# A small weight product moved behind the first two projections, and its bias load moved to a later semaphore

## The chip, the cores and the metric

The kernel runs on all 8 cores of one Trainium2 chip. Each core handles 4 of the 32 batches, and nothing is exchanged between cores. The time of a run is the device time of the slowest core, in microseconds (us).

## The reference, cut to what matters

Four residual layers follow one another: a linear cross attention, a low-rank mixture, a softmax attention with 32 heads, and a quantised feed-forward layer. Only the first one is touched:

```python
x = x + _L0_xattn_ref(_layernorm(x), ctx, ctx, Wq, Wk, Wv, Wo, bo, g)
# inside, for each batch b and each of 8 heads:
qh = softmax(Wq @ q, axis=-2) * SCALE
kh = softmax(Wk @ k, axis=-1)
vh = Wv @ v
context = einsum('bhdn,bhen->bhde', kh, vh)
out = einsum('bhde,bhdn->bhen', context, qh)
out = einsum('bcn,oc->bon', out, Wo) + bo[None, :, None]
```

## The kernel before

The kernel never forms `vh`. It multiplies `Wv` and `Wo` once, per head, into a small table `wvo` (step `value_output` on TensorE, then `scale_value_output` on ScalarE), and uses it in step `mix` after the context of keys and inputs is known.

Each engine runs a list of steps written out by hand: `PE_ORDER`, `ACT_ORDER`, `POOL_ORDER`, `DVE_ORDER`. A step named `project:n.j` is quarter j of batch n. An engine never runs a step before the one listed ahead of it; steps on different engines are tied by counting semaphores.

The steps around the change, for batch 0:

- SyncE issues the loads in a fixed order: the first 128 rows of x, context batch 0 (`cn`), a small weight vector, `wv_raw`, `wo_raw`, the bias `bo`, the rest of x, context batch 1, and so on. `wv_raw` and `wo_raw` lie in the buffer `kexp[1]`, which batch 1's exponentials overwrite later.
- VectorE normalises x (L1126), splits it and the weights into a high and a low part (`weights_low`, L1159; `first_stack_low`, L1133). GpSimd makes the low part of the context (`stack_c_low`, L997). ScalarE makes the high parts (`stack_c`, L698; `stack_x`, L691).
- TensorE: `value_output` (L428, 8 products of 64x64 in 16 instructions, into the banks `gmp` and `op`), then `project:0.0` to `project:0.3`. Each projection is two matmuls for the queries (L378, L379) and two for the keys (L386, L387), each of 512 columns. `project:0.2` waits until `subtract_q:0.0` has emptied the query bank and `exp_k:0.0` the key bank. `transpose_k:0.0` (L407) waits for all four `exp_k:0.j`.
- VectorE takes the maximum of queries and keys (`max_q`, L1164; `max_k`, L1170) and subtracts (`subtract_q`, L1178), in the order `max_q:0.0 max_k:0.0 subtract_q:0.0 max_q:0.1 max_k:0.1 subtract_q:0.1 max_k:0.2 normalise:1 sum_q:0.0 max_k:0.3`.
- ScalarE exponentiates: `exp_k` (L746) needs the `max_k` of the same quarter, `exp_q` (L752) needs `subtract_q`. `scale_value_output` is four instructions (L726) between `exp_k:0.0` and `exp_k:0.1`.

The bias is read by `store_output` (L772), late in the batch. Before the change its load counts on the semaphore `wvo_in`, on which `value_output` waits for all three loads.

Of the kernel before, what the change touches and what calls it, by code (L numbers as in the profile page):

```python
# [53 lines left out]


PE_ORDER = """
    value_output project:0.0 project:0.1 project:0.2 project:0.3 transpose_k:0.0 project:1.0 transpose_k:0.1
    transpose_k:0.2 project:1.1 context:0.0 context:0.1 project:1.2 transpose_k:0.3 project:1.3 transpose_q:0.0
    project:2.0 context:0.2 transpose_k:1.0 transpose_q:0.1 context:0.3 transpose_k:1.1 transpose_q:0.2
    project:2.1 transpose_q:0.3 mix:0 transpose_k:1.2 context:1.0 project:2.2 context:1.1 transpose_k:1.3  # L60
# [13 lines left out]
    attend:1  # L74
"""
ACT_ORDER = """
    stack_c:0 stack_x:0 stack_c:1 stack_x:1 context_high:0 exp_k:0.0 scale_value_output exp_k:0.1 exp_q:0.0
    exp_q:0.1 exp_k:0.2 stack_c:2 exp_k:0.3 copy_k:0.0 exp_q:0.2 copy_k:0.1 stack_x:2 exp_q:0.3 context_high:1
    store_context:0 copy_k:0.2 exp_k:1.0 exp_q:1.0 exp_k:1.1 copy_k:0.3 exp_k:1.2 exp_q:1.1 stack_c:3 copy_q:0.0
    exp_k:1.3 exp_q:1.2 copy_k:1.0 copy_q:0.1 copy_g:0 copy_q:0.2 copy_k:1.1 exp_k:2.0 copy_q:0.3 stack_x:3  # L80
    copy_k:1.2 exp_k:2.1 exp_q:1.3 copy_k:1.3 context_high:2 exp_q:2.0 exp_k:2.2 exp_q:2.1 store_context:1
# [86 lines left out]
def at_least(engine, sem, value):  # L168

    if not (isinstance(value, int) and value <= 0):  # L170
        engine.wait_ge(sem, value)
# [47 lines left out]
def decoder(nc, S, const, memory, dram, out):  # L219

    ident, consts = const
    x, ctx, ctx_t, wq_d, wk_d, wv_d, wo_d, bo_d, g_d, in_d, out_d, br_d, w_d, qk_d, f1_wq, f1_sc = dram
# [21 lines left out]
    with st:  # L244
# [10 lines left out]
        wv_raw = kexp[1][:, 0, 0:HC * L0_DH].rearrange("p (c e) -> p c e", c=HC)  # L255
        wo_raw = kexp[1][:, 1, 0:HC * L0_DH].rearrange("p (c e) -> p c e", c=HC)

        def rows(s):
            return slice(s * SEQ, s * SEQ + SEQ)
# [32 lines left out]
        @block.sync  # L292
        def _(sp):
            sp.dma_start(xres[:, 0:1, :], x[0:P, :].rearrange(
                "(t p) n -> p t n", p=P)).then_inc(S["x_first"], 16)

            def load_c(n):
                at_least(sp, S["c_stacked"], n - 1)
                sp.dma_start(cn[rows(n % 2), :], ctx[n * SEQ:(n + 1) * SEQ, :]).then_inc(S[f"c_in{n % 2}"], 16)

            def load_ct(n):
                at_least(sp, S["ct_split"], n - 1)
                sp.dma_start(cT[n % 2][:], ctx_t[n, :, :].rearrange("p (c t) -> p c t", c=HC)).then_inc(
                    S[f"ct_in{n % 2}"], 16)

            def load_context_weights(group):

                at_least(sp, S["ckv_low"], group - RAW_STAGES + 1)
                sp.dma_start(raw_kv[group % RAW_STAGES][:], w_d[group, :, 0:KV_COLS]).then_inc(
                    S[f"kv_in{group % RAW_STAGES}"], 16)  # L310

            def load_f1(c):
                integers, scales = f1_loaded[c]
                for dst, src in ((integers.bitcast(INT32), f1_wq), (scales, f1_sc)):
                    sp.dma_start(dst, src[:, c * HIDDEN:(c + 1) * HIDDEN]).then_inc(S[f"u_in{c}"], 16)

            load_c(0)
            sp.dma_start(qk_w[:], qk_d).then_inc(S["qk_in"], 16)
            for dst, src in ((wv_raw, wv_d), (wo_raw, wo_d), (bo[:], bo_d)):
                sp.dma_start(dst, src).then_inc(S["wvo_in"], 16)  # L320
            sp.dma_start(xres[:, 1:HP, :], x[P:HP * P, :].rearrange(
                "(t p) n -> p t n", p=P)).then_inc(S["x_rest"], 16)
            for n in range(HB - 2):
                load_c(n + 1)
                load_ct(n)
            load_c(HB - 1)
            for dst, src in ((w_in[:], in_d), (w_out[:], out_d), (g[:], g_d), (br[:], br_d)):
                sp.dma_start(dst, src).then_inc(S["f_in"], 16)
            for group in range(RAW_STAGES):
                load_context_weights(group)  # L330
            load_ct(HB - 2)
            load_ct(HB - 1)
            load_context_weights(RAW_STAGES)

            sp.wait_ge(S["o_stored"], HB)
            for s in range(2):
                sp.wait_ge(S[f"ct_stored{s}"], 16 * HP)
            for h in range(2):
                load_kq(sp, S, raw_kq, w_d, 0, h)
            for group in range(RAW_STAGES + 1, L1_KV):  # L340
                load_context_weights(group)

            sp.wait_ge(S["ystats_ready"], HP)
            for h in range(2):
                load_o(sp, S, raw_wo, w_d, 0, h)
            for group in range(1, L1_KV + 1):
                if group < L1_KV:
                    for h in range(2):
                        sp.wait_ge(S["kq_low"], PIECES * (group - 1) + (h + 1) * PIECES // 2)
                        load_kq(sp, S, raw_kq, w_d, group, h)  # L350
                if group >= 2:
                    for h in range(2):
                        sp.wait_ge(S["wo_low"], PIECES * (group - 2) + (h + 1) * PIECES // 2)
                        load_o(sp, S, raw_wo, w_d, group - 1, h)
                        if group == L1_KV and h == 0:

                            sp.wait_ge(S["kq_low"], PIECES * L1_KV)
                            for c in range(HC - 1):
                                load_f1(c)
            sp.wait_ge(S["wo_low"], PIECES * (L1_KV - 1) + PIECES // 2)  # L360
            load_f1(HC - 1)
            for k in range(HP):
                sp.wait_ge(S["out_ready"], k + 1)
                sp.dma_start(out[k * P:(k + 1) * P, :], pair_of(xres, k)).then_inc(S["stored"], 16)
            sp.wait_ge(S["stored"], 16 * HP)

        @block.tensor
        def _(pe):
# [53 lines left out]

            def value_output():

                pe.wait_ge(S["wvo_in"], 48)
                for r, bank in ((0, gmp), (1, op0)):
                    for c in range(HC):
                        last = nc.tensor.matmul(bank[0:SEQ, c * L0_DH:(c + 1) * L0_DH], wv_raw[rows(r), c, :],  # L428
                                                wo_raw[rows(r), c, :], start=True, stop=True)
                last.then_inc(S["wvo_done"], 1)  # L430
# [45 lines left out]
            def router_and_low(p):  # L476

                if p == 0:
                    pe.wait_ge(S["f_in"], 64)
                pe.wait_ge(S["yt_copied"], p + 1)  # L480
                for c in range(HC):
                    mm = nc.tensor.matmul(chain_bank[p][:, 0:NR], yT[:, c * P:(c + 1) * P], w_in[:, c, :],
                                          start=(c == 0), stop=(c == HC - 1))
                mm.then_inc(S["rl_done"], 1)
# [200 lines left out]
        def _(act):  # L685
# [82 lines left out]
            def store_output(n):  # L768

                r = rows(n % 2)  # L770
                act.wait_ge(S["o_done"], n + 1)
                nc.scalar.activation(pair_rows(obuf, n // 2, r), op0[r, :], ACT.Identity,  # L772
                                     bias=bo[r, :]).then_inc(S["o_stored"], 1)
# [333 lines left out]
        def _(dve):  # L1107
# [121 lines left out]
            def first_residual(p):  # L1229

                if p == 0:
                    dve.wait_ge(S["f_in"], 64)
                    link(nc.vector.tensor_scalar(g8[:], g[:], math.sqrt(SEQ), None, ALU.mult))
                    link(nc.vector.memset(small[:], 0.0))
                dve.wait_ge(S["rp_done"], p + 1)
                link(nc.vector.scalar_tensor_tensor(pair_of(scaled, p), pair_of(obuf, p), g8[:], chain_bank[p][:],
                                                    ALU.mult, ALU.mult))
                link(nc.vector.tensor_tensor(pair_of(xres, p), pair_of(xres, p), pair_of(scaled, p), ALU.add))
                link(nc.vector.bn_stats(ystats[:], pair_of(xres, p)))
                at_least(dve, S["yr_ready"], p)  # L1240
                nc.vector.memset(spare[:], 0.0)
                nc.vector.bn_aggr(ymom[:], ystats[:]).then_inc(S["ystats_ready"], 1)
# [198 lines left out]
def pair_of(t, p):  # L1441

    return t[:, p, :]
# [8 lines left out]
def pair_rows(t, p, r):  # L1452

    return t[r, p, :]
# [14 lines left out]
def load_kq(sp, sems, raw, w_d, g, h):  # L1469

    sp.dma_start(raw[h][:], w_d[g, :, h * KQ_HALF:(h + 1) * KQ_HALF]).then_inc(sems[f"kq_in{h}"], 16)


def load_o(sp, sems, raw, w_d, g, h):

    sp.dma_start(raw[h], w_d[g, :, W_O + h * O_HALF:W_O + (h + 1) * O_HALF]).then_inc(sems[f"wo_in{h}"], 16)
# [214 lines left out]
```

## Time and profile before

| what | value |
|---|---|
| three timed runs | 291.7, 291.91, 292.52 us; median 291.91 us |
| profiled execution, span of the slowest core | 289.9 us |
| spans of the eight cores | 287.1 to 289.9 us |
| median less that span | 2.0 us |
| busy share of the span, slowest core | TensorE 90%, VectorE 71%, ScalarE 71%, GpSimd 68% |

The profile records one execution, from the first to the last instruction of each core. The page has no separate device time for that execution; the timed runs hold the span and what lies around it, which the last but one row puts at about 2 us. TensorE's share is an average over stages; the change lies in the first 20 us, where TensorE is mostly waiting for other engines.

### The profile page before, as it was taken

The page shows a single profiled execution, that of the slowest core. Times are in us where ns is not written, and L with a number is a line of the kernel's source. Part 1 is how long each engine was busy: PE and PEld are TensorE (multiplying, and loading weights), DVE is VectorE, ACT ScalarE, POOL GpSimd, SP SyncE. Part 2 cuts the span into 40 slices and gives each one's busy share as a digit, 9 for nine tenths or more (in the row PEclk, how much of TensorE's full clock was granted, in tenths as well). Part 3 has the DMA queues.
Part 4 walks back from the last instruction along what each step waited for, and adds up shares of the span by engine and source line. Part 5 has one row for each costly group of instructions (what it writes and reads, how often), then busy time and mean ns, then how long its engine had stood idle before and what let it go on. Part 6 is the DMA issues. An engine that isn't in the chain of part 4 may idle for free.

```text
span 289.9 us, 4964 instructions; the slowest of 8 cores (287.1 to 289.9 us)
## 1 busy us (share of the span) xinstructions
PE 261.6 (90%) x1558; PEld 217.9 (75%) x1558; DVE 204.9 (71%) x414; ACT 206.0 (71%) x536; POOL 196.8 (68%) x222
## 2 busy tenths in 40 slices
PE   0558899997999759999899999999999999999895
PEld 0436676777577746989788898889888989988684
DVE  1897999999632865768776668665766576778863
ACT  2387898985765756999868787778778877577520
POOL 2548889978802895998968778877887788322460
PEclk9995999999999997999999999999999999999999
DMA  5485001220005983134550552355326520941001
GB/s 131 141 266 171 5 19 36 74 61 12 2 0 159 260 268 114 18 124 149 182 181 5 181 170 73 127 177 175 119 69 182 183 71 5 221 155 61 0 2 72
DMA packets 14009, 32.06 MB, mean 111 GB/s; under 512 B 5792, under 2 KB 6560, under 8 KB 13984
## 3 DMA queue, kind: packets, MB, share of 16 engines
q1 hardware_dynamic: 9536, 30.17, 34.4%
q10 hardware_dynamic: 4448, 1.57, 2.1%
q8 instruction: 13, 0.21, 0.3%
q14 instruction: 12, 0.10, 0.1%
HBM read 30.17 MB, written 0.52 MB: 106 GB/s over the span
## 4 chain that ended last, share of the span: by engine, by line
PE 76%; POOL 7%; DVE 7%; ACT 4%; issue 2%; DMA 2%; SPq 1%; ACTq 0%; POOLq 0%; DVEq 0%
PE tqp L1464 6%; PE tqp L1466 5%; PE tqp L1465 5%; PE op L1464 5%; PE op L446 5%; PE op L1466 5%; PE op L1465 5%; PE kp L590 4%; PE tkp L407 3%; PE kp L574 2%; PE gmp L1466 2%; PE gmp L1465 2%; PE gmp L1464 2%; PE qp L602 2%; PE qp L1464 2%
## 5 line engine op out<-in xcount | busy, mean ns | idle before, releaser
L1051 POOL TENSOR_TENSOR l_wkq<-raw_kq,l_wkq 128x768 fp32r<-128x768 f32 x32 | 60.4, 1891 | 8.4 <-ACT l_wkq L857 8.4
L911 ACT ACTIVATE p_exp<-kp,bias 128x128 f32<-128x128 f32 x64 | 22.7, 366 | 10.5 <-DVE bias L1346 10.5
L1464 PE MATMUL op<-l_wkq,latent_t 128*128 128x512 f32 x64 | 27.5, 430 | 0.7 <-DVE qs L1336 0.7
L1464 PE MATMUL tqp<-l_wo,oT 128*128 128x512 f32 x64 | 26.5, 414 | 0.9 <-issue 0.9
L857 ACT ACTIVATE l_wkq<-raw_kq 128x768 fp32r<-128x768 f32 x32 | 26.8, 843 | 0.3
L1076 POOL TENSOR_TENSOR p_norm<-p_exp,prec 128x512 f32<-128x512 f32 x16 | 21.8, 1365 | 7.5 <-DVE prec L1352 7.4
L1329 DVE TENSOR_REDUCE q_ss<-q_sq 128x4 f32<-128x512 f32 x16 | 11.0, 685 | 21.8 <-ACT q_sq L887 21.8
L1465 PE MATMUL op<-l_wkq,latent_t 128*128 128x512 f32 x64 | 25.5, 398 | 0.0
L1466 PE MATMUL op<-l_wkq,latent_t 128*128 128x512 f32 x64 | 25.5, 398 | 0.0
L1466 PE MATMUL tqp<-l_wo,oT 128*128 128x512 f32 x64 | 25.3, 395 | 0.0
L1465 PE MATMUL tqp<-l_wo,oT 128*128 128x512 f32 x64 | 25.2, 394 | 0.0
L1011 POOL TENSOR_TENSOR kT_l<-kT,kT_h 128x512 fp32r<-128x512 f32 x16 | 20.5, 1286 | 3.1 <-DVE kT_h L1196 1.7
L1004 POOL TENSOR_TENSOR qn<-qn,qrec 128x512 f32<-128x512 f32 x16 | 18.1, 1150 | 1.9 <-DVE qrec L1190 1.7
L1057 POOL TENSOR_TENSOR q_ms<-q_ss,consts 128x4 f32<-128x4 f32 x16 | 7.4, 461 | 16.6 <-DVE q_ss L1329 16.6
L1464 PE MATMUL gmp<-l_wkq,latent_t 128*128 128x256 f32 x64 | 18.4, 287 | 0.0
L1466 PE MATMUL gmp<-l_wkq,latent_t 128*128 128x256 f32 x64 | 18.1, 282 | 0.0
L1465 PE MATMUL gmp<-l_wkq,latent_t 128*128 128x256 f32 x64 | 17.9, 280 | 0.0
L590 PEld LDWEIGHTS kp<-kT_all,l_qT 128*128 128x128 f32 x128 | 16.4, 191 | 1.5 <-issue 0.5
L1058 POOL TENSOR_TENSOR q_r<-q_ms,consts 128x4 f32<-128x4 f32 x16 | 16.6, 1036 | 1.3
L590 PE MATMUL kp<-kT_all,l_qT 128*128 128x128 f32 x128 | 17.0, 276 | 0.1
L1464 PE MATMUL qp<-l_wo,context_t 128*128 128x256 f32 x48 | 14.4, 299 | 1.6 <-DVE l_wo L1280 1.6
L1464 PEld LDWEIGHTS op<-l_wkq,latent_t 128*128 128x128 f32 x64 | 12.4, 193 | 3.5 <-DVE qs L1336 0.9
(241 smaller groups left out, 893.5 us busy)
## 6 DMA issues: line engine op xcount, KB each, us to landing
raw_kq<-in_l_w SPq DMA_DIRECT2D x16, 768.0 KB, 5.0
raw_kv<-in_l_w SPq DMA_DIRECT2D x8, 512.0 KB, 8.0
obuf<-in_l_w SPq DMA_DIRECT2D x8, 512.0 KB, 5.6
raw_wo<-in_l_w SPq DMA_DIRECT2D x8, 512.0 KB, 4.0
context_t<-c_parts ACTq DMA_DIRECT2D x4, 256.0 KB, 3.1
raw_kq<-in_f_wq SPq DMA_DIRECT2D x3, 256.0 KB, 6.0
raw_kq<-in_f_sc SPq DMA_DIRECT2D x3, 256.0 KB, 8.3
xres<-in_x SPq DMA_DIRECT2D x2, 256.0 KB, 4.5
```

The lines of the kernel that those rows point to most:

```text
L446: mm = nc.tensor.matmul(op0[rows(n % 2), :], mT[n % 2][:, c, :], qxT[n % 2][:, c, :], start=(c == 0), stop=(c == HC - 1))
L590: mm = nc.tensor.matmul(sp_[:, at:at + P], qT[:, b, half * P:(half + 1) * P], keys(i, b), start=True, stop=True)
L857: nc.scalar.activation(kq(group, 0, q * KQ_PIECE, KQ_PIECE), raw_piece(raw_kq, q, KQ_PIECE), ACT.Copy).then_inc(S["kq_high"], 1)
L911: last = nc.scalar.activation(pe_[:, a, :], sp_[:, a * P:(a + 1) * P], ACT.Exp, bias=bias[:, a:a + 1], scale=L1_SCALE, accum_out=psum_[:, ...
L1004: nc.gpsimd.tensor_tensor(heads(qn[n % 2][:, j, :]), heads(qn[n % 2][:, j, :]), spread(qrec[:, n % 2, j, :], L0_DH), ALU.mult).then_inc(S[ ...
L1011: nc.gpsimd.tensor_tensor(kT_l[j % 2][:], kT[j % 2][:], plain(kT_h[j % 2][:]), ALU.subtract).then_inc(S["kt_low"], 1)
L1051: nc.gpsimd.tensor_tensor(kq(group, 1, q * KQ_PIECE, KQ_PIECE), raw_piece(raw_kq, q, KQ_PIECE), plain(kq(group, 0, q * KQ_PIECE, KQ_PIECE) ...
L1058: return nc.gpsimd.tensor_tensor(root[:], mean[:], consts[:, 0:n], ALU.pow)
L1076: nc.gpsimd.tensor_tensor(pn[:], pe_[:], spread(prec[:], P), ALU.mult).then_inc(S["p_normed"], 1)
L1464: nc.tensor.matmul(out, stationary[0], moving[0], start=first, stop=False)
L1465: nc.tensor.matmul(out, stationary[0], moving[1], start=False, stop=False)
L1466: return nc.tensor.matmul(out, stationary[1], moving[0], start=False, stop=last)
```

## The change

`value_output` moves from the head of `PE_ORDER` to the place behind `project:0.1`. `scale_value_output` moves in `ACT_ORDER` from behind `exp_k:0.0` to behind `exp_q:0.0`. The bias load moves from behind `wo_raw` on SyncE's queue to the end of the group that counts on `f_in`; `value_output` now waits for two loads, and the waits on `f_in` ask for five loads instead of four. The first `store_output` gets a wait on `f_in`.

```diff
--- before.py
+++ after.py
@@ -54,7 +54,7 @@
 
 
 PE_ORDER = """
-    value_output project:0.0 project:0.1 project:0.2 project:0.3 transpose_k:0.0 project:1.0 transpose_k:0.1
+    project:0.0 project:0.1 value_output project:0.2 project:0.3 transpose_k:0.0 project:1.0 transpose_k:0.1
     transpose_k:0.2 project:1.1 context:0.0 context:0.1 project:1.2 transpose_k:0.3 project:1.3 transpose_q:0.0
     project:2.0 context:0.2 transpose_k:1.0 transpose_q:0.1 context:0.3 transpose_k:1.1 transpose_q:0.2
     project:2.1 transpose_q:0.3 mix:0 transpose_k:1.2 context:1.0 project:2.2 context:1.1 transpose_k:1.3
@@ -74,8 +74,8 @@
     attend:1
 """
 ACT_ORDER = """
-    stack_c:0 stack_x:0 stack_c:1 stack_x:1 context_high:0 exp_k:0.0 scale_value_output exp_k:0.1 exp_q:0.0
-    exp_q:0.1 exp_k:0.2 stack_c:2 exp_k:0.3 copy_k:0.0 exp_q:0.2 copy_k:0.1 stack_x:2 exp_q:0.3 context_high:1
+    stack_c:0 stack_x:0 stack_c:1 stack_x:1 context_high:0 exp_k:0.0 exp_k:0.1 exp_q:0.0
+    scale_value_output exp_q:0.1 exp_k:0.2 stack_c:2 exp_k:0.3 copy_k:0.0 exp_q:0.2 copy_k:0.1 stack_x:2 exp_q:0.3 context_high:1
     store_context:0 copy_k:0.2 exp_k:1.0 exp_q:1.0 exp_k:1.1 copy_k:0.3 exp_k:1.2 exp_q:1.1 stack_c:3 copy_q:0.0
     exp_k:1.3 exp_q:1.2 copy_k:1.0 copy_q:0.1 copy_g:0 copy_q:0.2 copy_k:1.1 exp_k:2.0 copy_q:0.3 stack_x:3
     copy_k:1.2 exp_k:2.1 exp_q:1.3 copy_k:1.3 context_high:2 exp_q:2.0 exp_k:2.2 exp_q:2.1 store_context:1
@@ -316,7 +316,7 @@
 
             load_c(0)
             sp.dma_start(qk_w[:], qk_d).then_inc(S["qk_in"], 16)
-            for dst, src in ((wv_raw, wv_d), (wo_raw, wo_d), (bo[:], bo_d)):
+            for dst, src in ((wv_raw, wv_d), (wo_raw, wo_d)):
                 sp.dma_start(dst, src).then_inc(S["wvo_in"], 16)
             sp.dma_start(xres[:, 1:HP, :], x[P:HP * P, :].rearrange(
                 "(t p) n -> p t n", p=P)).then_inc(S["x_rest"], 16)
@@ -324,7 +324,7 @@
                 load_c(n + 1)
                 load_ct(n)
             load_c(HB - 1)
-            for dst, src in ((w_in[:], in_d), (w_out[:], out_d), (g[:], g_d), (br[:], br_d)):
+            for dst, src in ((w_in[:], in_d), (w_out[:], out_d), (g[:], g_d), (br[:], br_d), (bo[:], bo_d)):
                 sp.dma_start(dst, src).then_inc(S["f_in"], 16)
             for group in range(RAW_STAGES):
                 load_context_weights(group)
@@ -422,7 +422,7 @@
 
             def value_output():
 
-                pe.wait_ge(S["wvo_in"], 48)
+                pe.wait_ge(S["wvo_in"], 32)
                 for r, bank in ((0, gmp), (1, op0)):
                     for c in range(HC):
                         last = nc.tensor.matmul(bank[0:SEQ, c * L0_DH:(c + 1) * L0_DH], wv_raw[rows(r), c, :],
@@ -476,7 +476,7 @@
             def router_and_low(p):
 
                 if p == 0:
-                    pe.wait_ge(S["f_in"], 64)
+                    pe.wait_ge(S["f_in"], 80)
                 pe.wait_ge(S["yt_copied"], p + 1)
                 for c in range(HC):
                     mm = nc.tensor.matmul(chain_bank[p][:, 0:NR], yT[:, c * P:(c + 1) * P], w_in[:, c, :],
@@ -768,6 +768,8 @@
             def store_output(n):
 
                 r = rows(n % 2)
+                if n == 0:
+                    act.wait_ge(S["f_in"], 80)
                 act.wait_ge(S["o_done"], n + 1)
                 nc.scalar.activation(pair_rows(obuf, n // 2, r), op0[r, :], ACT.Identity,
                                      bias=bo[r, :]).then_inc(S["o_stored"], 1)
@@ -1229,7 +1231,7 @@
             def first_residual(p):
 
                 if p == 0:
-                    dve.wait_ge(S["f_in"], 64)
+                    dve.wait_ge(S["f_in"], 80)
                     link(nc.vector.tensor_scalar(g8[:], g[:], math.sqrt(SEQ), None, ALU.mult))
                     link(nc.vector.memset(small[:], 0.0))
                 dve.wait_ge(S["rp_done"], p + 1)
```

## Rows read from the trace of the kernel before

**Rows 1.** All cores: span from first to last instruction, mean granted TensorE clock.
```profile
core 2: 289.9 us, clock 0.982
core 3: 289.9 us, clock 0.988
...
core 5: 289.1 us, clock 0.988
```

**Rows 2.** Order of time, core 3, TensorE: start, length (us), line, idle before.
```profile
12.53 0.76 PE L378 MATMUL qp<-l_wq_h,x_stack 128*128 128x512 f32 x1 [0.47 <-DVE x_stack L1133]
...
16.08 0.67 PE L378 MATMUL qp<-l_wq_h,x_stack 128*128 128x512 f32 x1
...
18.56 0.40 PE L387 MATMUL kp<-c_stack,l_wk_l 128*128 128x512 f32 x1
...
21.20 1.12 PE L407 MATMUL tkp<-ident,kexp 128*128 128x128 f32 x4 [2.24 <-ACT kexp L746]
...
29.28 0.60 PE L407 MATMUL tkp<-ident,kexp 128*128 128x128 f32 x4
```

**Rows 3.** Order of time, core 3, ScalarE.
```profile
15.34 0.69 ACT L746 ACTIVATE kexp<-kp,knmax 128x512 f32<-128x512 f32 x1 [2.19 <-DVE knmax L1170]
...
16.01 0.36 ACT L726 ACTIVATE l_wvo<-gmp 64x256 f32<-64x256 f32 x1
...
17.32 0.69 ACT L746 ACTIVATE kexp<-kp,knmax 128x512 f32<-128x512 f32 x1
...
19.05 0.67 ACT L746 ACTIVATE kexp<-kp,knmax 128x512 f32<-128x512 f32 x1
...
20.36 0.69 ACT L746 ACTIVATE kexp<-kp,knmax 128x512 f32<-128x512 f32 x1
...
46.35 0.69 ACT L772 ACTIVATE obuf<-op,l_bo 64x512 f32<-64x512 f32 x1 [0.53 <-PE op L446]
```

**Rows 4.** Order of time, core 3, VectorE.
```profile
10.81 1.57 DVE L1133 TENSOR_TENSOR x_stack<-xn,x_stack 64x512 fp32r<-64x512 f32 x1
...
12.41 0.69 DVE L1159 TENSOR_TENSOR l_wk_l<-kexp,l_wk_h 128x512 fp32r<-128x512 f32 x1
...
16.41 0.68 DVE L1170 TENSOR_REDUCE knmax<-kp 128x1 f32<-128x512 f32 x1
...
17.99 0.69 DVE L1170 TENSOR_REDUCE knmax<-kp 128x1 f32<-128x512 f32 x1 [0.30 <-PE kp L387]
...
19.65 0.68 DVE L1170 TENSOR_REDUCE knmax<-kp 128x1 f32<-128x512 f32 x1
```

**Rows 5.** Order of time, core 2, TensorE.
```profile
10.32 0.80 PE L428 MATMUL gmp<-kexp 64*64 64x64 f32 x5 [10.32 <-DMA l_bo<-in_l_bo]
...
11.85 0.79 PE L378 MATMUL qp<-l_wq_h,x_stack 128*128 128x512 f32 x1
...
20.41 0.66 PE L407 MATMUL tkp<-ident,kexp 128*128 128x128 f32 x4 [2.10 <-ACT kexp L746]
...
29.47 0.60 PE L407 MATMUL tkp<-ident,kexp 128*128 128x128 f32 x4
```

**Rows 6.** Order of time, core 2, VectorE.
```profile
9.61 1.57 DVE L1133 TENSOR_TENSOR x_stack<-xn,x_stack 64x512 fp32r<-64x512 f32 x1
```

**Rows 7.** Order of time, core 5, TensorE.
```profile
20.72 0.66 PE L407 MATMUL tkp<-ident,kexp 128*128 128x128 f32 x4 [2.10 <-ACT kexp L746]
...
27.56 0.60 PE L407 MATMUL tkp<-ident,kexp 128*128 128x128 f32 x4
```

**Rows 8.** Order of time, core 3, GpSimd.
```profile
10.23 1.60 POOL L997 TENSOR_TENSOR c_stack<-cn,c_stack 64x512 fp32r<-64x512 f32 x1
...
12.49 1.76 POOL L997 TENSOR_TENSOR c_stack<-cn,c_stack 64x512 fp32r<-64x512 f32 x1
```

**Rows 9.** Order of time, core 3, SyncE's DMA issues.
```profile
4.67 0.43 SPq L320 DMA_DIRECT2D l_bo<-in_l_bo  x1
...
16.36 0.43 SPq L328 DMA_DIRECT2D br<-in_ffn_br  x1
```

## The prediction

> **What bounds the stretch.** I read the spans of the cores first, then each engine's instructions in order of time on the two slowest cores and on one faster core, from 9 to 30 us, since every moved instruction lies there. The reader is to see three things.
>
> First, on core 3, one of the two slowest cores [rows 1], the product `value_output` does not hold up the projections. Before `project:0.0` TensorE stood idle for another 0.47 us, and what ended that idle time was VectorE's x_stack, not the bias [rows 2]. On core 2, as slow, it is the other way round: the product waited for the bias until 10.32, and the first projection followed it at 11.85 without a pause [rows 5].
>
> Second, from `max_k:0.0` on the work is a relay. VectorE makes a maximum, ScalarE exponentiates it, and only after `exp_k:0.3` can TensorE go on with `transpose_k:0.0`: at 21.20 it had been idle for 2.24 us, released by ScalarE's kexp [rows 2].
>
> Third, in this relay ScalarE had a hole that the table filled. `exp_k:0.0` began at 15.34, the four L726 instructions ran from 16.01, and `exp_k:0.1` began at 17.32 [rows 3], while its maximum was done at 16.41 + 0.68 = 17.09 [rows 4]. So the table kept `exp_k:0.1` back by some 0.2 us only, though it takes 17.32 - 16.01 = 1.31 us.
>
> **Part 1, the table on ScalarE.** Behind `exp_q:0.0` there is no hole. `exp_k:0.1` starts 0.2 us earlier, as it then waits for its maximum alone (a handover costs 0.03: 19.65 + 0.68 = 20.33, exp at 20.36 [rows 3, 4]). Then come `exp_q:0.0`, the 1.31 us of L726, `exp_q:0.1` and `exp_k:0.2`, back to back. `exp_k:0.2` moves by 1.31 - 0.2 = 1.1 us, from 19.05 to about 20.15, and behind it on the same engine `stack_c:2`, `exp_k:0.3` and the copies. `exp_k:0.3` started on VectorE's word at 20.36, so a little of this could be swallowed there; I keep 1.1.
>
> **Part 2, the product on TensorE.** Its 16 instructions and the switch to the next weights took 11.85 - 10.32 = 1.53 us [rows 5]. On core 3 they would start where `project:0.2` did, at 16.08, and `project:0.2` would start at 17.61. It took 17.99 - 16.08 = 1.91 us from its first matmul to `max_k:0.2` [rows 2, 4]. At this pace `max_k:0.2` starts at 19.52, 1.53 later, `max_k:0.3` 1.66 behind it as before (19.65 - 17.99), and `exp_k:0.3` at 21.18 + 0.68 + 0.03 = 21.89, which is 1.5 later than before. That is the upper end. The trace does not show the product on a warm engine; below 1.53 its price can fall to nothing, and then Part 1 decides with 1.1. The row next to this place is the last matmul of `project:0.3`: 0.40 us, against 0.67 for the first of `project:0.2` [rows 2], so here the clock goes from its lower level (1.2 GHz) to its upper one (2.4 GHz). With `project:0.2` on the faster side of that step TensorE and VectorE are no later than ScalarE. I take 1.1 for both parts together: they run side by side, and only the later counts.
>
> **Part 3, the head of TensorE's list.** Nothing is gained on core 3: x_stack ends at 10.81 + 1.57 = 12.38 and the first projection starts at 12.53 with or without the product [rows 2, 4]. On core 2 x_stack ends at 9.61 + 1.57 = 11.18 [rows 6]; with the same 0.15 of handover the projection starts at 11.33 instead of 11.85, a gain of 0.5, and the net there is 1.1 - 0.5 = +0.6.
>
> **Part 4, the bias and the waits.** SyncE's queue loses one issue of 0.43 us at 4.67 and gets one behind `br` at 16.36 [rows 9]; the loads between come up to 0.4 earlier, the raw weights behind about as before. The first reader of the bias is `store_output:0` at 46.35 [rows 3], some 29 us behind the new issue, and TensorE's and VectorE's waits on `f_in` come later still. That cover hides the moved load and the added wait of ScalarE; without it the price would be the lateness of the load itself. I take nothing. The earlier loads feed batch 1, which isn't on the relay, but they let GpSimd's `stack_c_low:1` start earlier, and there lies a risk (third rival).
>
> **Does a delay at 20 us reach the end?** From the transposes at 29.47, 29.28 and 27.56 to the ends of cores 2, 3 and 5 it is 260.4, 260.6 and 261.5 us [rows 1, 2, 5, 7]. A core that arrives 1.7 or 1.9 us later does not get that time back in full, if at all: the rest differs by 1.1 at most, and I take the delay as kept.
>
> **The sum.** Core 3: 289.9 + 1.1 = 291.0; core 2: 289.9 + 0.6 = 290.5. The slowest is core 3. The median of the timed runs is 291.91, 2.0 above the profiled span, which I take as what lies around it: 291.0 + 2.0 = **293.0 us**, 0.4% slower. What this kernel's measurement can tell from no change is about 0.3%, or 0.9 us: 291.0 to 292.8 counts as the same. The likeliest case's own range is 292.8 to 293.6, from 1.1 and the 1.5 of Part 2 with some scatter.
>
> **Rivals.**
>
> *The slowest cores are those that the product held up.* Then core 2's +0.6 decides: 292.5, no change that can be told. For it: core 2 is as slow as core 3. Against it: core 5, 0.8 us behind them, and core 3 are to lose the whole 1.1 if they are of the other sort. Chance 0.22.
>
> *The clock no longer falls.* Cores 2 and 3 ran the stretch between the two transposes shown in 9.06 and 8.08 us, core 5 in 6.84 [rows 2, 5, 7]; on core 3 the first four transposes took 1.12 instead of 0.66, so the clock had gone down after the idle time. All three had been idle for 2.1 us or more before [rows 2, 5, 7], so the length of the pause alone doesn't decide it. If the product fills the pause, core 3 gets 1.2 back and core 2 2.2; core 5 is slowest with 289.1 + 1.1 = 290.2, and the time is 292.2. Against it: the pause ends later too. Chance 0.10.
>
> *GpSimd gets ahead of VectorE, or more cores fall in clock.* On core 3 GpSimd's second `stack_c_low` started at 12.49, behind `weights_low:1` at 12.41, and took 1.76 instead of the 1.60 of the first [rows 4, 8]. While the first ran from 10.23, VectorE's x_stack took 1.57 against 0.69 for `weights_low:1` [rows 4, 8]. If the earlier load lets GpSimd start over 0.08 us earlier, `weights_low:1` can be stretched by 1.57 - 0.69 = 0.9, and the keys' half of `project:0.0` with the first maximum moves by as much: 293.9. A further fall like core 2's in place of core 3's costs 2.2 - 1.2 = 1.0: 294.0. Chance 0.12 for the two. The Trainium skill, SBUF — State Buffer, section "Who interferes with whom", says that GpSimd and a VectorE instruction with two SBUF inputs share an exclusive lock and that the one that starts second is blocked. By that rule the moved load speaks against the change on a late core, with the 0.9 of this rival; the 1.57 of x_stack agrees with it.
>
> *Faster: the first loads land sooner without the bias among them.* The place is x_stack of the late cores: each us by which its inputs land earlier goes straight to the end. It decides for faster only from a gain of 2.0 us on, which eats the 1.1 and another 0.9: 291.0 or less. Core 3's x_stack would have to start at 8.8, earlier than core 2's 9.61 [rows 4, 6], and the bias was issued at 4.67, behind the loads that x_stack needs. Chance 0.08.
>
> **Chances and range.** Main case 0.48; slower cases 0.48 + 0.12 = 0.60, same 0.22 + 0.10 = 0.32, faster 0.08. The range reaches down to the second rival and up past the third: 292.0 to 294.2.
>
> **What would show it.** Right: on most cores L726 runs without a gap behind `exp_q:0.0`, `exp_k:0.2` starts about 1.1 us later than before on cores whose first projection still waits for x_stack, and the first transposes too; TensorE shows 16 small matmuls between the second and the third projection. Wrong: `exp_k:0.2` within 0.4 us of its old place; x_stack earlier on all cores; a clock that stays up on the slowest cores; or spans that do not follow the transposes.

## The result and the profile after

| set of runs | before, median | after, median | ratio, 95% interval |
|---|---|---|---|
| the change | 292.52 us | 294.28 us | 1.0073 [1.0045, 1.0101] |
| repeat (e8) | 292.51 us | 293.25 us | 1.0026 [1.0010, 1.0043] |
| repeat (e12), another chip than e8 | 293.04 us | 294.09 us | 1.0038 [1.0020, 1.0056] |

The kernel became slower. The first set lies 0.08 us above the upper end of the range. Of the 1.3 us by which it misses the forecast of 293.0, 0.6 is the level of that set, whose kernel before ran at 292.52 and not at the 291.91 of three runs; the other 0.7 is the change's, 1.76 us instead of 1.1. Ratios, and the core spans and counts of cores below, leave out executions in which one die was disturbed; the medians hold all of them.

The profiled execution of the changed kernel took 293.99 us, 2.2 more than its slowest core's span, where the prediction had added 2.0. These are the spans of its cores and their mean granted clock:

```profile
core 0: 288.7 us, clock 0.998
...
core 3: 288.2 us, clock 0.994
core 4: 291.8 us, clock 0.982
...
core 6: 291.4 us, clock 0.982
```

Core 4 is the slowest with 291.8 us, 1.9 more than before [rows 1]. Its TensorE, in order of time (start, length, line, idle before and what ended it):

```profile
12.22 0.76 PE L378 MATMUL qp<-l_wq_h,x_stack 128*128 128x512 f32 x1 [12.22 <-DVE x_stack L1135]
...
15.90 0.74 PE L428 MATMUL gmp<-kexp 64*64 64x64 f32 x5
...
17.01 0.51 PE L378 MATMUL qp<-l_wq_h,x_stack 128*128 128x512 f32 x1
...
18.75 0.39 PE L387 MATMUL kp<-c_stack,l_wk_l 128*128 128x512 f32 x1
21.87 0.66 PE L407 MATMUL tkp<-ident,kexp 128*128 128x128 f32 x4 [2.74 <-ACT kexp L746]
...
23.31 1.06 PE L407 MATMUL tkp<-ident,kexp 128*128 128x128 f32 x4
...
26.94 0.63 PE L379 MATMUL qp<-l_wq_l,x_stack 128*128 128x512 f32 x1
...
30.95 0.60 PE L407 MATMUL tkp<-ident,kexp 128*128 128x128 f32 x4
```

The 1.9 us can be laid out along these rows and those of core 3 before [rows 2]:

| stretch | core 3 before | core 4 after | difference |
|---|---|---|---|
| start of the first projection | 12.53 | 12.22 | -0.31 |
| to the first transposes | 8.67 | 9.65 | +0.98 |
| to the fourth transposes | 8.08 | 9.08 | +1.00 |
| to the end of the span | 260.62 | 260.85 | +0.23 |

The second line is the relay; ScalarE's rows of core 4 show it:

```profile
16.82 0.69 ACT L746 ACTIVATE kexp<-kp,knmax 128x512 f32<-128x512 f32 x1 [1.01 <-DVE knmax L1172]
...
17.50 0.62 ACT L752 ACTIVATE qn<-qn 128x512 f32<-128x512 f32 x1
18.02 0.37 ACT L726 ACTIVATE l_wvo<-gmp 64x256 f32<-64x256 f32 x1
...
19.34 0.63 ACT L752 ACTIVATE qn<-qn 128x512 f32<-128x512 f32 x1
19.87 0.67 ACT L746 ACTIVATE kexp<-kp,knmax 128x512 f32<-128x512 f32 x1
...
21.05 0.67 ACT L746 ACTIVATE kexp<-kp,knmax 128x512 f32<-128x512 f32 x1
```

`exp_k:0.1` now waits for its maximum alone. The table stands without a gap behind `exp_q:0.0` and takes 19.34 - 18.02 = 1.32 us. `exp_k:0.2` starts 19.87 - 12.22 = 7.65 us after the first projection; before it was 19.05 - 12.53 = 6.52 [rows 2, 3]. That is 1.1 us later.

The third line of the table is the clock. The granted clock of core 4's TensorE is the last figure but two of each of these stretches of 2 us:

```profile
20.00:22.00 2.00, 0.13 (x1) 0.13 (x2) 2.00 (x5) 1.82 (x5) 0.71 (x2) 1.00 0.67 199
22.00:24.00 2.00, 2.00 (x12) 1.68 (x12) 1.91 (x5) 1.12 (x2) 1.92 (x3) 0.82 0.98 303
24.00:26.00 2.00, 0.73 (x4) 0.40 (x3) 2.00 (x4) 1.60 (x4) 2.00 (x3) 0.50 0.99 332
26.00:28.00 2.00, 2.00 (x8) 1.71 (x7) 1.20 (x3) 2.00 (x6) 1.92 (x3) 0.50 1.04 344
28.00:30.00 2.00, 2.00 (x6) 1.52 (x6) 1.82 (x5) 1.31 (x4) 1.63 (x3) 0.50 0.25 55
30.00:32.00 2.00, 1.54 (x9) 1.08 (x7) 0.85 (x2) 0.42 (x1) 1.98 (x2) 0.97 0.00 0
```

The clock fell behind TensorE's pause, in which the engine was busy for 0.13 of 2 us, and stayed at its lower level (0.50, 1.2 GHz) up to 30 us. Such a drop behind the pause before the first transposes is called a fall below. At the lower level four transposes took 1.06 us (at 23.31), at the upper one 0.60 (at 30.95). Before the change such a long fall came on one core of eight, core 2, and a short one on core 3 [rows 2, 5]; in this execution the long fall came on six cores and the short one on core 3. The pause had been 2.1 to 2.2 us on all eight cores. It is now 2.7 to 3.2 us on seven, and 1.60 on core 0, the only core without a fall. Its end moved by 1.1 us, and its beginning moved less: the product took 17.01 - 15.90 = 1.1 us on core 4, where the clock rose while it ran, and `project:0.2` and `project:0.3` behind it ran at the upper clock. From the first matmul of `project:0.2` to the last of `project:0.3` it was 18.75 - 17.01 = 1.74 us, against 18.56 - 16.08 = 2.48 before [rows 2], where `project:0.2` still ran at the lower one.

On core 0 something else happened. Its TensorE:

```profile
11.91 0.77 PE L378 MATMUL qp<-l_wq_h,x_stack 128*128 128x512 f32 x1 [11.91 <-DVE x_stack L1135]
...
15.59 0.79 PE L428 MATMUL gmp<-kexp 64*64 64x64 f32 x5
...
17.12 0.79 PE L378 MATMUL qp<-l_wq_h,x_stack 128*128 128x512 f32 x1
...
20.27 0.63 PE L387 MATMUL kp<-c_stack,l_wk_l 128*128 128x512 f32 x1
22.50 0.66 PE L407 MATMUL tkp<-ident,kexp 128*128 128x128 f32 x4 [1.60 <-ACT kexp L746]
...
29.46 0.60 PE L407 MATMUL tkp<-ident,kexp 128*128 128x128 f32 x4
```

The clock stayed at its lower level through the product and both projections behind it: the product took 17.12 - 15.59 = 1.53 us, and the last matmul of `project:0.3` took 0.63 instead of 0.39. So the projections, not the table, became late, and the first transposes came 22.50 - 11.91 = 10.59 us after the first projection instead of 9.65. The pause was shorter for that, and from the first to the fourth transposes it took 6.96 us instead of 9.08.

The bias: its issue on SyncE's queue, its landing (the last figure of the second fence, us from issue to landing), and its first reader, all on core 4.

```profile
16.52 0.43 SPq L328 DMA_DIRECT2D l_bo<-in_l_bo  x1
```
```profile
l_bo<-in_l_bo SPq DMA_DIRECT2D x1, 0.5 KB, 6.3
```
```profile
48.08 0.68 ACT L774 ACTIVATE obuf<-op,l_bo 64x512 f32<-64x512 f32 x1 [0.57 <-PE op L446]
```

It landed at 22.8, 25 us before its reader, which TensorE released.

### The profile page after: what moved, and what is told of

It reads as the page before. It is cut to its first block, busy times and chain, and to the rows that moved or that the text cites. A ratio compares the mean times of both kernels' runs of the same rounds, so it can differ in the third digit from the quotient of the medians.

```text
span 291.8 us, 4965 instructions; the slowest of 8 cores (288.2 to 291.8 us)
## 1 busy us (share of the span) xinstructions
PE 261.5 (90%) x1558; PEld 218.0 (75%) x1558; DVE 205.2 (70%) x414; ACT 206.1 (71%) x536; POOL 197.5 (68%) x222
## 4 chain that ended last, share of the span: by engine, by line
PE 75%; DVE 8%; POOL 7%; ACT 5%; issue 4%; ACTq 0%; POOLq 0%; DVEq 0%
PE tqp L1466 6%; PE tqp L1468 5%; PE tqp L1467 5%; PE op L1466 5%; PE op L446 5%; PE op L1467 5%; PE op L1468 5%; PE kp L590 4%; PE tkp L407 3%; PE kp L574 2%; PE gmp L1468 2%; PE gmp L1467 2%; PE gmp L1466 2%; PE qp L602 2%; PE qp L1466 2%
## 5 line engine op out<-in xcount | busy, mean ns | idle before, releaser
L378 PE MATMUL qp<-l_wq_h,x_stack 128*128 128x512 f32 x16 | 8.2, 510 | 13.2 <-DVE x_stack L1135 12.2
```

## The experiments

Two accounts stood against each other. By the first, the table's new place on ScalarE makes the loss: 1.1 us through the relay, and the rest through falls of the clock behind the longer pause. By the second, the loss comes from the product's place on TensorE, or from the moved load and its wait. "Core span" below is the mean over the eight cores and a kernel's executions; differences of it are taken between kernels of the same chip.

**The table alone** (e1). The kernel before, with one step of ScalarE moved:

```diff
-    ... exp_k:0.0 scale_value_output exp_k:0.1 exp_q:0.0 exp_q:0.1 ...
+    ... exp_k:0.0 exp_k:0.1 exp_q:0.0 scale_value_output exp_q:0.1 ...
```

> Only the table's place in ScalarE's list is changed; product and bias stay as in the kernel before. Theory one, the table's place: the four L726 instructions no longer lie in ScalarE's hole, exp_k:0.2 and the first transposes come 1.1 us later on every core, TensorE's pause before them grows from about 2.1 to over 3 us, and the clock falls on most cores instead of two; the time is 293.8 to 294.8 us, most or all of the change's loss. Rival, the product between the projections: the table's place is hidden, exp_k:0.2 moves by under 0.4 us and the time is within 0.4 us of the kernel before (about 292.5).

Measured: 294.89 us against 292.57, 1.0078 [1.0064, 1.0093], just above the range that was expected. The table's place alone is enough for a loss as large as the change's. The pause became 3.0 to 3.25 us on all eight cores, and all eight fell in clock, two of them for longer than any core of the kernel before (10.18 and 10.26 us between the two transposes). Core 4 of this kernel, with 31.15 - 22.09 = 9.06 us between the two transposes:

```profile
22.09 0.66 PE L407 MATMUL tkp<-ident,kexp 128*128 128x128 f32 x4 [3.21 <-ACT kexp L746]
...
31.15 0.60 PE L407 MATMUL tkp<-ident,kexp 128*128 128x128 f32 x4
```

**The bias alone** (e4). The changed load order and waits, with the product and the table in their old places:

```diff
-            for dst, src in ((wv_raw, wv_d), (wo_raw, wo_d), (bo[:], bo_d)):
+            for dst, src in ((wv_raw, wv_d), (wo_raw, wo_d)):
...
-            for dst, src in ((w_in[:], in_d), (w_out[:], out_d), (g[:], g_d), (br[:], br_d)):
+            for dst, src in ((w_in[:], in_d), (w_out[:], out_d), (g[:], g_d), (br[:], br_d), (bo[:], bo_d)):
```

> Only the bias load is moved and value_output waits for two loads; product and table stay in their places of the kernel before. Theory one: the cores whose first projection waited for x_stack gain nothing, the others up to 0.5 us; the time is 292.0 to 292.6 us. Rival, the bias at the head held up the slowest cores: 291.6 us or less. Second rival, the earlier loads let GpSimd block VectorE on late cores: 293.2 us or more.

Measured: 292.22 us, 1.0006 [0.9990, 1.0021]. The moved load and its wait cost nothing that can be told.

**Keeping TensorE busy in the pause** (e2 in the changed kernel, e3 in the kernel before). Six matmuls whose result nobody reads are issued behind `project:0.3`; their bank is written anew by `transpose_q` later:

```diff
-    ... project:0.3 transpose_k:0.0
+    ... project:0.3 keep_busy transpose_k:0.0
+            def keep_busy():
+
+                for _ in range(6):
+                    nc.tensor.matmul(tqp[:], wq_h[:, 0:P], wq_h[:], start=True, stop=True)
```

> The changed kernel with six matmuls of 512 columns, whose result nobody reads, on TensorE behind project:0.3, ahead of the first transposes. Theory one, part two (the clock): the pause shrinks from 2.9 to about 1.5 us, the clock stays up on nearly all cores, the stretch from the first to the fourth transposes takes 6.9 us instead of up to 9.1, while the first transposes still come 1.1 us late; the time falls to 292.5 to 293.4 us. Rival: the fall of the clock is not what sets the slowest core, the time stays at 294.0 to 294.6 us.

Measured: 293.27 us, 1.0018 [1.0005, 1.0032]. The pause left was 1.0 to 1.9 us, and under 0.2 on two cores on which the clock stayed low through `project:0.3`; two cores still fell, those with the longest pauses (1.85 and 1.87).

> The kernel before with the same six matmuls. Theory one: its slowest cores too were those whose clock fell in the pause, so the time drops by 0.8 to 1.5 us to 291.0 to 291.7 us. Rival: the clock does not set the slowest core; the time stays at 292.2 to 292.8 us.

Measured: 291.45 us, 0.9961 [0.9947, 0.9975], faster than both kernels. Core 4 of it shows the six matmuls, the pause that they left, and 26.66 - 19.83 = 6.83 us between the transposes; no core fell in this pause.

```profile
17.55 1.54 PE L435 MATMUL tqp<-l_wq_h 128*128 128x512 f32 x6
19.83 0.66 PE L407 MATMUL tkp<-ident,kexp 128*128 128x128 f32 x4 [0.73 <-ACT kexp L751]
...
26.66 0.60 PE L407 MATMUL tkp<-ident,kexp 128*128 128x128 f32 x4
```

So the kernel before already paid for falls: its core span drops by 0.9 us (288.81 to 287.90) without them.

**The product without the table on the path** (e5). The changed kernel, with the table in two halves behind `exp_k:0.3` and `exp_q:0.2`:

```diff
-    scale_value_output exp_q:0.1 exp_k:0.2 stack_c:2 exp_k:0.3 copy_k:0.0 exp_q:0.2 copy_k:0.1
+    exp_q:0.1 exp_k:0.2 stack_c:2 exp_k:0.3 scale_value_output:0 copy_k:0.0 exp_q:0.2 scale_value_output:1 copy_k:0.1
```

> The changed kernel with the table split in two halves and put into later holes of ScalarE's list: two L726 behind exp_k:0.3, two behind exp_q:0.2. Theory one: ScalarE is no longer the late engine, and what is left is the product between the projections, which holds VectorE's max_k:0.2: from the first projection to the first transposes 9.2 us on cores whose clock is up at the product (8.5 before, 9.65 in the changed kernel), with fewer falls of the clock; the time is 292.9 to 293.7 us. Rival, the product is free where the clock is up: 8.5 to 8.7 us and 292.2 to 292.7 us.

Measured: 293.91 us against 292.51, 1.0029 [1.0008, 1.0050], above the range that was expected. Taking the table off the path did not bring the time back: the product between the projections costs too. From the first projection to the first transposes it took 8.85 us on core 3, where the product took 0.89 us at the upper clock; 9.6 to 9.7 on cores 0, 4 and 6, where it took 1.5 us and the clock had risen by its end; and 10.59 on core 1, where the clock stayed low through `project:0.3`. (On cores 2, 5 and 7 GpSimd held up VectorE besides; see the last section.) On core 1 `max_k:0.2` waited for TensorE, and `exp_k:0.2` for that maximum; core 1, first VectorE, then ScalarE:

```profile
18.15 0.69 DVE L1174 TENSOR_REDUCE knmax<-kp 128x1 f32<-128x512 f32 x1 [2.16 <-PE kp L387]
```
```profile
18.87 0.69 ACT L748 ACTIVATE kexp<-kp,knmax 128x512 f32<-128x512 f32 x1 [1.63 <-DVE knmax L1174]
```

So the second account holds in part: the product's place alone delays the transposes by 0.3 to 2.1 us against the 8.53 of most cores before, and by 0.5 to 2.3 against the 8.33 of most cores of e7 (below), whose table stands as late. Both moves together cost little more than the table alone (e10 and e9, below), as they run side by side.

**The table alone, with six matmuls in the pause** (e6: the edits of e1 and e3).

```diff
-    ... exp_k:0.0 scale_value_output exp_k:0.1 exp_q:0.0 exp_q:0.1 ...
+    ... exp_k:0.0 exp_k:0.1 exp_q:0.0 scale_value_output exp_q:0.1 ...
-    ... project:0.3 transpose_k:0.0
+    ... project:0.3 keep_busy transpose_k:0.0
```

> Only the table's place in ScalarE's list is changed, and the six idle matmuls stand behind project:0.3. Theory one: the relay stays 1.1 us late (9.65 us from the first projection to the first transposes), but the clock stays up on most cores; the time is 1.1 us above the kernel before with the same matmuls (291.45), that is 292.3 to 292.9 us, against 294.89 without them. Rival, the loss is of another kind than these two: 293.5 us or more.

Measured: 293.58 us, 1.0029 [1.0009, 1.0048], above what was expected. The six matmuls left a pause of 1.83 to 1.86 us, and four of eight cores still fell. Core 2, which fell (30.88 - 21.81 = 9.07 us between the transposes), and core 0, which did not (28.40 - 21.56 = 6.84), have the same pause:

```profile
21.81 0.66 PE L407 MATMUL tkp<-ident,kexp 128*128 128x128 f32 x4 [1.84 <-ACT kexp L751]
...
30.88 0.60 PE L407 MATMUL tkp<-ident,kexp 128*128 128x128 f32 x4
```
```profile
21.56 0.66 PE L407 MATMUL tkp<-ident,kexp 128*128 128x128 f32 x4 [1.83 <-ACT kexp L751]
...
28.40 0.60 PE L407 MATMUL tkp<-ident,kexp 128*128 128x128 f32 x4
```

**More matmuls in the pause** (e9: the table alone with 11; e10: the changed kernel with 10; e11, on the same chip, as their zero: the bias alone with six). The edit is that of e3 with another count:

```diff
-                for _ in range(6):
+                for _ in range(11):
```

> Only the table's place in ScalarE's list is changed, now with eleven idle matmuls, which fill the whole pause (3.2 us without them, 1.8 with six). Theory one: no core falls in clock any more, the relay alone is left: 9.65 us from the first projection to the first transposes, 6.9 from there to the fourth, and the time is 1.1 us above the kernel before with its six matmuls (291.45), that is 292.3 to 292.8 us. Rival, the clock is not what keeps the six-matmul version at 293.58: 293.2 us or more.

Measured: 292.73 us against 293.04, 0.9983 [0.9959, 1.0007]. Core 4 keeps the delay of the relay (the transposes come 9.65 to 9.68 us after the first projection on seven cores) and loses the fall (28.42 - 21.59 = 6.83):

```profile
18.19 2.65 PE L435 MATMUL tqp<-l_wq_h 128*128 128x512 f32 x11
21.59 0.66 PE L407 MATMUL tkp<-ident,kexp 128*128 128x128 f32 x4 [0.75 <-ACT kexp L751]
...
28.42 0.60 PE L407 MATMUL tkp<-ident,kexp 128*128 128x128 f32 x4
```

> The changed kernel with ten idle matmuls, which fill its whole pause. Theory one: hardly a core falls, the relay is 1.1 us late, on cores whose product runs at the lower clock up to 2 us: 292.4 to 293.0 us. Rival: 293.2 us or more, so a part of the loss lies in neither the relay nor the clock.

Measured: 292.83 us, 0.9989 [0.9968, 1.0010]; no core fell.

> A candidate: product and table in their places of the kernel before, the bias loaded late, six idle matmuls. Theory one: as the kernel before with the matmuls, and up to 0.2 us better: 290.9 to 291.6 us, with no core whose clock falls at 20 us. Rival, the earlier loads cost on late cores: 291.8 us or more.

Measured: 292.85 us by the median of all executions, 291.99 by those that the ratio counts, 0.9970 [0.9947, 0.9994]; no core fell. Both lie above the expected 290.9 to 291.6, in what the rival named; but the kernel before stood at 293.04 on this chip, and the ratio's interval overlaps that of e3. A cost of the earlier loads is thus not shown.

These three, with the kernel before and the changed one (e12 below) on the same chip, split the loss. Core spans: 287.89 with all in its old place and no falls (e11), 289.02 with the table moved and no falls (e9), 289.14 with the whole change and no falls (e10), 288.87 before, 289.93 after (e12).

| part of the core span | table alone | whole change | before |
|---|---|---|---|
| delay, no falls, above e11 | 289.02 - 287.89 = 1.13 | 289.14 - 287.89 = 1.25 | 0 |
| falls of the clock | 1.9 | 289.93 - 289.14 = 0.79 | 288.87 - 287.89 = 0.98 |

The 1.9 is from the chip of e1 and e3: 290.96 - 287.90 = 3.06, less 1.13. Each entry is uncertain by about 0.2, from the scatter between executions. So the table alone buys both, 1.1 us of relay and 1.0 of further falls. In the whole change the falls took no more of the mean over cores than before, though in the profiled execution seven cores showed one. The relay remains.

The clocks of all executions say the same. In the profiled executions of all these kernels 36 cores have a mean granted clock of 0.988 or less, and 34 of them had a fall; four more cores fell and read higher. Of the kernel before 57, 52 and 50% of all cores read so low (on the chips of e1, e8 and e12), of e1 90%, of the changed kernel 44% in the first set, 33% in e8 and 40% in e12; of e3, e7, e9, e10 and e11, where no profiled core fell, 1 to 3%. The change thus did not bring more falls. Two of eight in the profiled execution before were few, and seven of eight after were many.

**No bias, no product in the way, table late, six matmuls** (e7: the bias as in e4, the product at the head of TensorE's list, the table's places of e5, and `keep_busy`).

```diff
-    ... exp_k:0.0 scale_value_output exp_k:0.1 exp_q:0.0 exp_q:0.1 exp_k:0.2 stack_c:2 exp_k:0.3 copy_k:0.0 exp_q:0.2 copy_k:0.1
+    ... exp_k:0.0 exp_k:0.1 exp_q:0.0 exp_q:0.1 exp_k:0.2 stack_c:2 exp_k:0.3 scale_value_output:0 copy_k:0.0 exp_q:0.2 scale_value_output:1 copy_k:0.1
-    ... project:0.3 transpose_k:0.0
+    ... project:0.3 keep_busy transpose_k:0.0
```

> A candidate: product at the head as before, bias loaded late, table in the later holes, and the six idle matmuls. Theory one: no table between exp_k:0.0 and exp_k:0.1 gives 0.2 us, the bias up to 0.5 us on cores that waited for it, the matmuls hold the clock; the halves of the table may push the copies behind the transposes by 0.1 to 0.5 us. 290.8 to 291.6 us. Rival, the halves cost more in the copies than the hole gave: 291.6 to 292.4 us.

Measured: 291.15 us, 0.9962 [0.9939, 0.9985]. No better than e3: the 0.2 us gained ahead of `exp_k:0.1` went for the greater part to the copies that the table pushes, as the transposes then took 6.96 to 7.0 us instead of 6.83.

**The changed kernel again** (e8 and e12, on two chips, no edit).

> The changed kernel once more beside the others. Both theories: 293.8 to 294.6 us, 0.5 to 0.9% above the kernel before; on most cores the first transposes come 9.6 to 9.7 us after the first projection and the clock falls behind them.

Measured: 293.25 us, 1.0026 [1.0010, 1.0043], below what was expected.

> The changed kernel a third time, for its two results so far lie 1.03 us apart (294.28 and 293.25), beside other kernels on one chip. Theory one: between 293.2 and 294.4 us, and the time follows how many cores fall: the slowest core has a lowered clock in most executions.

Measured: 294.09 us, 1.0038 [1.0020, 1.0056]. Core 4 of e12 had a pause of 2.94 us and a long fall; three other cores fell too. In e8 three cores fell, and on three cores the clock stayed low through `project:0.3`.

The three profiled executions of the changed kernel show what goes with a fall. On 14 of their 24 cores the product took at most 1.11 us, for the clock had risen before it or rose early in it (on six cores 0.89 or 0.90 us); there the pause was 2.74 to 3.22 us, and all 14 fell. On the other 10 it took 1.28 to 1.53 us, for the clock rose late in it or behind it; there the pause was 1.59 to 2.59 us, and none fell. A clock that rises early thus makes the work ahead of the pause shorter and the pause longer. When it rises differs from core to core; with the product at the head of the list the last matmul of `project:0.3` took 0.39 or 0.40 us on all 64 cores of eight kernels, with the product between the projections 0.63 on 11 of 48.

The change makes the kernel slower by 0.3 to 0.7%. The core span of the first set is 289.94 us, that of e12 289.93; what differs is the slowest core, which lies 2.6 us above that mean in the first set, 1.5 in e8 and 1.8 in e12. Why is open.

## Why the prediction was right in direction and short in size

**Right: Part 1.** The table's 1.31 us was 1.32, the 0.2 us ahead of `exp_k:0.1` came back, and `exp_k:0.2` moved by 1.1 us. Without falls the moved table costs 1.13 us of core span (e9 above e11).

**Right for most cores: Part 2.** The product took 1.1 us on core 4, where the clock rose in it, and hid beside the table. Its upper end was too low: 1.5 was worked out for a late product in front of projections that keep their pace, while on a core that keeps the lower clock through `project:0.2` and `project:0.3` the delay of the transposes is 10.59 - 8.67 = 1.9 us against core 3 before (core 0; e5's core 1 shows it with the table out of the way). With ten matmuls behind it, it was more (11.2 to 11.4 us to the transposes on three cores of e10).

**Right in its mechanism: Part 3.** In the profiled execution before, the first projection of cores 1, 2 and 7 waited for the product and started 0.7 to 1.0 us behind x_stack; now it starts 0.14 to 0.15 behind it on all eight cores. What that gives can't be read core by core, as the loads arrive anew in each execution. Core 2's first projection, for one, began at 10.68 and its span shrank to 289.6 while others grew.

**Right: Part 4.** The bias costs nothing that can be told (e4). The third rival's collision with GpSimd did not happen in the profiled executions before and after. It did on one to three cores of five experiments, two of them with the old order of loads (e3, e9), so the moved load alone does not cause it.

**Wrong: the clock, and the level.** The step that failed is the sum's slowest core. It took core 3 with the short fall that it happened to have, had no term for falls, and put the rival "more cores fall in clock" together with another at 0.12. Of the pause the prediction said only that its end moves; its beginning does not move as far, so on seven of eight cores the pause grew from 2.1 or 2.2 to 2.7 or more. In the profiled execution core 4, the slowest, paid for a long fall where core 3 had paid for a short one: 9.08 us instead of 8.08, the 1.0 that the rival named. That the set came out at 294.28, where the rival said 294.0, is in part luck, for the rival started from 291.91; from the set's own 292.52 it would have said 294.6.

The second mis-sized term is the level. 289.9 + 2.0 stood for a kernel that ran at 292.52 in this set and at 292.5 to 293.0 on other chips. That is 0.6 of the miss. The profiled execution was a quick one: its slowest core took 289.9 us, while the slowest core of an execution takes 290.4 to 290.8 in the mean on the three chips.

The other sets show the limit of the first reading. By their ratios they rose by about 0.8 and 1.1 us, no more than the relay, and falls became neither more frequent nor dearer in the mean over cores. What the runs showed is thus a delay of 1.1 to 1.25 us of core span, as forecast, plus falls that the kernel before had as well, whose number differs from execution to execution and which count fully when they hit the core that is latest anyway. Why the slowest core of the first set lay further above the others stays open; so the 0.7 us of that set beyond the forecast is traced to a longer fall in its one profiled execution only.

**Mostly right: the delay is kept to the end.** From the fourth transposes to the end it took 260.1 to 260.9 us on six cores, inside the old 260.4 to 261.5 or just below. But it took 259.2 on core 0 and 258.3 on core 3. Those two lack a second drop of the clock, near 110 us, that core 4 and the other five have. TensorE there, first core 4, then core 0, each with the stretch behind it:

```profile
110.94 0.33 PE L489 MATMUL kp<-ident,low 128*128 128x128 f32 x1 [1.80 <-DVE low L1260]
```
```profile
112.00:114.00 2.00, 2.00 (x4) 1.01 (x3) 0.59 (x1) 1.96 (x7) 0.14 (x1) 0.51 0.84 335
```
```profile
108.02 0.33 PE L489 MATMUL kp<-ident,low 128*128 128x128 f32 x1 [0.85 <-DVE low L1260]
```
```profile
110.00:112.00 2.00, 2.00 (x10) 1.61 (x9) 1.44 (x4) 1.56 (x2) 0.64 (x1) 1.00 0.54 144
```

A pause of 1.80 us stands ahead of the one and of 0.85 ahead of the other. Why it is shorter on those cores was not tried.

## What to carry to other kernels

A step that fills a hole in a relay between engines is not free to move, even by two places: ask what it holds back where it stands (here 0.2 us) and where it goes (here 1.1). Then look at the engine that waits at the end of the relay, at both ends of its pause, since its beginning need not move with its end. One profiled execution can show seven falls on eight cores where all executions together show no more than before: count over all of them before giving a fall a price. Where TensorE's clock falls behind a pause and nothing can shorten it, matmuls that nobody reads can be worth trying: they gave 0.4% here, in the kernel that had not been changed.

## What the runs showed of the hardware that was not expected

The clock did not go by the length of the pause alone. Pauses of 2.1 to 2.2 us left six cores of the kernel before at the upper clock and took two down. With 1.83 to 1.86 us, behind projections and six filling matmuls, four cores of e6 fell and four did not. In the changed kernel 2.3 to 2.6 us left five cores of e8 and e12 at the upper clock, and 2.74 us or more took all 14 down. With 0.6 to 0.8 us (e3, e9) none fell. A fall cost 1.0 to 1.3 us between the two transposes where it was short, 2.2 where it was long, and 3.3 to 3.4 on two cores of e1.

GpSimd and VectorE hold each other up by the order in which they start. On core 1 of e2 GpSimd started first, at 12.41, and `weights_low:1` took 1.68 us instead of 0.69 [rows 4]; first GpSimd, then VectorE:

```profile
12.41 1.27 POOL L1004 TENSOR_TENSOR c_stack<-cn,c_stack 64x512 fp32r<-64x512 f32 x1
```
```profile
12.55 1.68 DVE L1166 TENSOR_TENSOR l_wk_l<-kexp,l_wk_h 128x512 fp32r<-128x512 f32 x1
```

That core was 0.8 us later for it: `exp_k:0.0` came 3.6 us after its first projection instead of 2.81. The Trainium skill, SBUF — State Buffer, section "Who interferes with whom", says that a VectorE instruction with two SBUF inputs contends with a GpSimd instruction that reads SBUF, and that issue order decides who blocks; the trace agrees, roughly: the one ended at 12.41 + 1.27 = 13.68 and the other at 12.55 + 1.68 = 14.23, 0.55 later, where `weights_low:1` by itself takes 0.69.
